# The order of layer 3 and the transposes in a two-layer-pipelined expert kernel

**Trace summary.** How to read it: one execution, slowest core, us unless ns; L and a number is a source line. 1 busy time by engine, 2 the same in 40 slices (tenths; PEclk the granted TensorE clock), 3 DMA queues, 4 the chain that set the end, 5 groups by cost and what they waited for, 6 DMA issues and landing times.

```text
span 571.8 us, 13183 instructions
## 1 busy us (share of the span) xinstructions
PE 494.0 (86%) x3929; PEld 485.3 (85%) x3930; DVE 326.1 (57%) x467; ACT 312.9 (55%) x639; POOL 217.0 (38%) x353
## 2 busy tenths in 40 slices
PE   5960747999999999999999999999999999983354
PEld 5950647999999999999999999999999999983343
DVE  1149974746744484476347733675385673334977
ACT  2560834447833775485457644873675763447323
POOL 3014053243444543454434544445444453431300
PEclk9999987999999999999999999999999999996659
DMA  7950003511241114114111421123111136542217
GB/s 238 369 234 1 0 19 128 222 55 40 58 165 51 46 46 183 37 55 183 55 37 37 165 73 55 37 92 138 46 46 46 37 119 224 164 120 92 73 34 261
DMA packets 28609, 58.35 MB, mean 102 GB/s; under 512 B 4016, under 2 KB 20784, under 8 KB 27440
## 3 DMA queue, kind: packets, MB, share of 16 engines
q1 hardware_dynamic: 20832, 37.78, 18.8%
q0 software_dynamic: 6912, 18.88, 10.5%
q10 hardware_dynamic: 848, 1.47, 0.7%
HBM read 44.76 MB, written 13.37 MB: 102 GB/s over the span
## 4 chain that ended last, share of the span: by engine, by line
PE 82%; DVE 13%; issue 2%; ACT 1%; DMA 1%; SPq 1%; DVEq 0%; ACTq 0%
PE bank L1043 18%; PE bank L1044 18%; PE bank L1047 18%; PE bank L1071 6%; PE bank L1073 6%; PE bank L1072 6%; PE bank L989 5%; PE bank L1055 3%; DVE stage L934 2%; DVE amax L939 2%; DVE room L962 2%; PE bank L1016 1%; DMA slot<-in_xT 1%; PE bank L1129 1%; PE bank L975 1%
## 5 line engine op out<-in xcount | busy, mean ns | idle before, releaser
L588 ACT ACTIVATE bank<-bank,b_col 128x256 f32<-128x256 f32 x280 | 113.3, 443 | 150.3 <-PE bank L1047 128.1
L1043 PE MATMUL bank<-h1T_rounded,ring 128*128 128x256 f32 x560 | 140.8, 284 | 3.6 <-DVE h1T_rest L871 3.6
L1044 PE MATMUL bank<-h1T_rounded,ring 128*128 128x256 f32 x560 | 140.5, 283 | 0.0
L1043 PEld LDWEIGHTS bank<-h1T_rounded,ring 128*128 128x128 f32 x560 | 106.8, 191 | 3.9 <-issue 3.8
L1044 PEld LDWEIGHTS bank<-h1T_rounded,ring 128*128 128x128 f32 x560 | 106.7, 191 | 0.0
L871 DVE TENSOR_TENSOR h2T_rest<-bank,h2T_rounded 128x512 fp32r<-128x512 f32 x70 | 47.0, 687 | 101.9 <-ACT h2T_rounded L591 101.9
L482 POOL DMA_INDIRECT pair_rows<-y_both,put_now x70 | 76.9, 1099 | 56.7 <-DVE y_both L902 33.2
L1047 PE MATMUL bank<-h1T_rest,ring 128*128 128x256 f32 x560 | 90.0, 283 | 0.0
L1071 PE MATMUL bank<-ring,h2T_rounded 128*128 128x256 f32 (+1 forms) x280 | 83.0, 296 | 7.4 <-issue 7.4
L466 POOL DMA_INDIRECT rows<-in_x,take_now x72 | 71.2, 989 | 41.6 <-POOL take_now L462 29.4
L877 DVE TENSOR_TENSOR ring<-stage,ring x60 | 69.5, 1220 | 24.5 <-ACT ring L531 22.7
(11 more groups left out here) (185 smaller groups left out, 756.4 us busy)
## 6 DMA issues: line engine op xcount, KB each, us to landing
stage<-in_w SPq DMA_DIRECT2D x8, 2048.0 KB, 7.2
slot<-in_xT SPq DMA_DIRECT2D x8, 512.0 KB, 10.1
room<-in_x SPq DMA_DIRECT2D x8, 512.0 KB, 10.0
room<-pair_rows SPq DMA_DIRECT2D x4, 1024.0 KB, 5.5
stage<-pair_rows SPq DMA_DIRECT2D x4, 1024.0 KB, 5.3
out<-room SPq DMA_DIRECT2D x8, 512.0 KB, 2.9
rows<-in_x,take_now POOLq DMA_INDIRECT x72
pair_rows<-y_both,put_now POOLq DMA_INDIRECT x70, 2.5
```

Of the source, the lines that this page charges most:

```text
L588: last = nc.scalar.activation(part, part, ACT.Relu, bias=bias[:, bass.ds(e * MK + (2 * b + m), 1)])
L1043: PE.matmul(dst, rounded, part, start=(k == 0), stop=False)
L1044: PE.matmul(dst, rest, part, start=False, stop=False)
```

**Timings so far.**

| what | value |
|---|---|
| median of 3 runs | 569.84 us (568.91 to 570.05) |
| the profiled execution's own time | 573.81 us |
| its span | 571.8 us, mean granted clock 0.956 |
| busy: TensorE, its weight loads | 494.0, 485.3 us |
| busy: VectorE, ScalarE, GpSimd | 326.1, 312.9, 217.0 us |
| chain that ended last: TensorE, VectorE | 82%, 13% |
| split of a weight piece (L877, VectorE) | 60 times, 1,220 ns |
| transposes (L1055, TensorE), one in a run of four | 272 ns, pipelined |
| feature split (L891, then L893, VectorE) | 0.68 us, 0.69 us |

**Computes.**

```python
h1 = relu(einsum('bsh,ehm->bsem', x, W1) + b1)
h2 = relu(einsum('bsem,emn->bsen', h1, W2) + b2)
out_e = einsum('bsen,enh->bseh', h2, W3) + b3
cond = einsum('bseh,bse->bsh', out_e, cw)      # cw: weights of the two chosen experts
w_scale = mean(abs(weight))
q_weight = sign(weight) * (abs(weight) > 0.5 * w_scale)
i_scale = max(abs(cond)) / 127
q_input = clip(round(cond / i_scale), -128, 127)
result = x + einsum('bsk,ok->bso', q_input, q_weight) * w_scale * i_scale + bias
```

**Modification.** TensorE does the transposes behind layer 3 and no longer ahead of it. VectorE adds the bias to the results ahead of splitting the features, and no longer behind it.

```diff
             def turn(tile, n, last=False):          # VectorE
                 if not last:
                     rest_of_hidden(tile, n, p_l1, h1T_rounded, h1T, h1T_ready)
-                    features(tile, n + 1)
                 if later(tile, n, 1):
                     results(tile, n - 1)
                 if not last:
+                    features(tile, n + 1)
                     split_some(tile, n)
                     rest_of_hidden(tile, n, p_l2, h2T_rounded, h2T, h2T_ready)
...
-                    transpose_rows(tile, n + 1)      # TensorE
                 if later(tile, n, 1):
                     results(tile, n - 1, (tile + (n - 1)) % 2 if last else (n - 1) % 2)
                 if not last:
+                    transpose_rows(tile, n + 1)
                     filled = pe.value_load(pace_w2[0:1, bass.ds(i, 1)], min_val=EC - W3_PIECES, max_val=FILL * E)
                     pe.wait_ge(chunks_done, filled)
                     pe.wait_ge(h1T_ready, 2 * i + 2)
```

**Outcome.** The edit cost 3.6% of the run time.

The changed kernel takes 589.91 us (589.63 to 590.06, 4 runs); the kernel before took 569.45 us beside it. The ratio is 1.0359, with a 95% interval of 1.0341 to 1.0376: 20.5 us slower, where 7 us were forecast.

What follows compares the result with a forecast made beforehand. The prediction took TensorE to bound the turns. Terms of 0.49 and 0.7 us made 1.2 us a pair, 8.3 us at most for seven pairs, taken as 7 us: 577.0 us, between 572.5 and 580.5 in 8 cases of 10.

Steps and rivals of the forecast that it cites:

- TensorE bounds the turns, and undelayed turns keep their length: Turns with no weights split just before: TensorE should take as long as it did, as no instruction is removed.
- The pairs of turns with weight splits are the weak spot, seven of them: Pairs of turns splitting an expert's weights: VectorE reaches the rest of layer 2 late; seven pairs lose 1.2 us each.
- 0.49 us a pair for transposes that no longer cover a wait: First turn of a pair: layer 3 can't start earlier, so the transposes behind it come on top, 0.49 us.
- 0.7 us a pair for VectorE's new order: Second turn of a pair: the feature split follows the result bias, making the last rest of layer 2 about 0.7 us later.
- 7 us in place of 8.3, as some pairs may have slack: Over seven pairs: 7 x 1.2 gives 8.3 us at most; 7 us taken because some pairs may have slack.
- The way to the other side, 0.1 us saved in each of 35 turns: Layers 1 and 3 join without the switch to transposes; with slack in the pairs, 566.5 us; faster by over 0.2%: 0.08.

**Why the direction was right and the size was not.**

**What slowed the kernel.** The change lost 20.5 us (569.45 to 589.91 us), and 18.7 us of that lie in seven pairs of turns in which an expert's weights are split: 2.67 us more in each. The cause has two parts of about equal size. The first is a loop: VectorE's result bias waits for layer 3, and the feature split, the weight split, the rest of layer 2 and the next layer 3 then follow it one after the other. With VectorE's new order alone the kernel took 579.85 us against 570.04, and a pair 1.44 us more. The second is a collision of two engines: later transposes start GpSimd later, so its residual bias (an addition of 128x256 in SBUF) falls into VectorE's weight split, and a run of four splits takes 5.33 and 5.23 us in place of 4.63. With only that bias moved out of the split, and all else as in the change, the kernel took 579.78 us, against 568.91 us of the kernel before beside it: 10.9 us of loss in place of 20.5. So each of these two runs leaves about the loop's half; no run shows the other half at its full size without the loop.

The steps of the forecast (577.0 us), one by one:

**TensorE bounds the turns, and undelayed turns keep their length: right.** All but the last of these turns took 11.8 to 12.3 us in both kernels, and TensorE was busy 494.0 and 494.2 us.

**The pairs of turns with weight splits are the weak spot, seven of them: right.** Layer 3 waits there 14 times and 20.6 us in all, where it waited seven times and 3.5 us.

**0.49 us a pair for transposes that no longer cover a wait: the wrong item.** With the transposes left ahead of layer 3 and only VectorE's order changed, a pair lost 1.44 us, more than the whole 1.2 us forecast. With the transposes behind layer 3 and the collision taken away it took no longer (25.84 us a pair, and 25.90 with the transposes ahead). The length of a delayed turn is that of the loop from layer 3 through VectorE to the next layer 3, and four transposes on TensorE are not in it as long as VectorE handles the result bias first.

**0.7 us a pair for VectorE's new order: the right mechanism, mis-sized.** The split starts 0.76 us later behind layer 3 in the first turn, and 0.60 us in the second. Both count in full, since each turn of a pair runs through the whole loop. Together the two terms came near the loop's price by chance: 1.2 us forecast, 1.36 us measured in the profile of the change (0.76 plus 0.60).

**7 us in place of 8.3, as some pairs may have slack: wrong.** All seven pairs took 27.11 to 27.14 us. There was no slack anywhere.

**The step that failed: no term for GpSimd.** The forecast counted VectorE's split at its old duration and followed the order of operations on TensorE and VectorE alone. GpSimd's start is released by the transposes, and that release moved by the length of layer 3. The split's growth, 0.70 and 0.60 us, is 1.3 us a pair and 9.1 us in seven: most of the gap between 577.0 and 589.91 us. The rows to look at were there before: GpSimd's residual bias ended at 304.30 us and its copies at 304.53, and the split began at 305.77, so a start later by the length of layer 3, about 2.9 us, had to bring them together.

**The way to the other side, 0.1 us saved in each of 35 turns: did not happen.** Undelayed turns took 11.8 us as before. The first matmul behind the transposes is followed after 0.21 us in the kernel before (299.69 to 299.90, layer 3) and after 0.20 us in the changed one (298.42 to 298.62, layer 2), where the others follow after 0.12 us: the cost of the switch moved along with the transposes.

**What was hardly a cause.** VectorE waited 30.3 us in all for late scatters in the changed kernel. With the bias moved out of the split these waits were still 22.0 us and the ratio to the kernel before was 1.0184 (1.0157 to 1.0211); with all of GpSimd's small operations moved ahead the waits were gone and the ratio was 1.0167 (1.0150 to 1.0184), and a pair took 25.8 us in both. The turns right behind the pairs are about 1.5 us longer in the changed kernel, and 1.1 us of it lie in three in which VectorE waits 5.7 to 5.8 us for a scatter. In two of them layer 1, which waits for VectorE's features, starts about 0.2 us late by that. With the bias moved out these three turns took 11.9 us; what else makes the turns behind the pairs longer is not shown.

**Why the parts don't simply add.** With GpSimd's gather held until layer 3 and the other engines in their old order, the splits grew to 5.17 us but the time to 575.63 us only (570.04 us for the kernel before): the old order let VectorE catch up between the two splits of a pair. With the transposes alone moved the time was 589.44 us: features that wait for transposes and a bias behind them lengthen the loop (the split begins 7.41 us after layer 3, and not 6.84), and the later split in turn meets less of the residual bias (4.87 and 4.63 us).

**What to carry to other kernels.**

Ask of each moved operation which buffers it sets free and which engine starts on that; then lay that engine's moved work over what the bounding engine does at the new time, and don't take the old durations for granted there. Where two engines wait for each other within a turn, add up the whole loop from a start to the same start of the next turn, for each candidate order; here four transposes moved to later on TensorE added nothing to a pair (25.84 us, and 25.90 with them in their old place), as they didn't join that loop. A small operation of an engine with time to spare can be put ahead of that engine's DMA issues (about 1.0 us each), and here that took back half of the loss.

**What the runs showed of the hardware.**

VectorE's split of weights (two inputs in SBUF, 128x1024) and GpSimd's residual bias (two inputs, 128x256) exclude each other. The residual bias that started 0.02 us ahead of a split (327.72 and 327.74) kept its 0.75 us, and the four splits took 0.60 us longer. The one that started 0.20 us behind a split took 1.77 us, and the four splits still took 0.70 us longer. Where the bias was ahead, the first of the four pieces took 1.82 us and the others 1.21 us; where it came second, the first took 1.39 us, the second 1.75 us and the others 1.21 us. The line's own durations in the changed kernel (ns, least, median and most):

```profile
L877 DVE TENSOR_TENSOR ring<-stage,ring x60: 1210/1212/1841, 99.3 to 484.9; - x60
```

The Trainium skill, SBUF — State Buffer, section "Who interferes with whom", says: "A DVE instruction with two SBUF inputs contends with a GpSimd instruction that reads SBUF" (DVE is VectorE). It calls the port pair that the two share an exclusive lock, and says that the order of issue decides who blocks. The trace agrees, with 1.77 us for the bias that came second and 1,841 ns for the slowest piece of split against 1,212.

GpSimd's copies of 128 row numbers pay for the split but don't slow it: two of them took 0.30 us outside a split and 2.18 to 2.40 us inside, with the split at 4.63 us in both cases. GpSimd's DMA issue also grew inside a split, from 1.02 to 2.00 us with VectorE's order changed alone, and there too the split kept its 4.63 us. From the timeline of GpSimd in that run, beside the split that starts at 310.36:

```profile
309.11 1.02 POOL L482 DMA_INDIRECT pair_rows<-y_both,put_now  x1 [0.84 <-POOL put_now L477]
310.43 2.00 POOL L482 DMA_INDIRECT pair_rows<-y_both,put_now  x1 [0.30 <-issue]
```

Records of GpSimd's spans are rough, so the 2.00 us tell that the issue was held up and not by how much.
